# Two-layer attention kernel: first queries stored early, a two-home search, a shared sum late in layer 0, and layer 1's first inputs prepared in layer 0

## The chip, the cores and the metric

The kernel runs on one core of one Trainium2 chip. The metric is the device time of one execution in microseconds (us). A core has five engines with queues of their own, executed in order: TensorE (PE, its weight loads shown as PEld), VectorE (DVE), ScalarE (ACT), GpSimd (POOL) and SyncE (SP), which here issues every DMA. They meet in semaphores.

## The reference

Layer 0 is an attention block over 8 images of 512 channels and 32x32 pixels, layer 1 a second one with a Mish network. Cut to what matters:

```python
# layer 0, per image
xf = (x * cw[:, :, None, None]).reshape(B, C, N).transpose(0, 2, 1)      # gated x
Q, K, V = (heads_split(xf @ W.T + b) for W, b in ((Wq, bq), (Wk, bk), (Wv, bv)))   # 8 heads of 64
scores = Q @ K.T / d ** 0.5
w = softmax(scores + (1 - mf * mf.T) * NEG, axis=-1)                     # mask from a 7x7 grid
y = layernorm(xf + (w @ V) @ Wo.T + bo, gamma, beta)
# layer 1, on layer 0's result x
q, k, v = conv1x1(x, Wq) + PE, conv1x1(x, Wk) + PE, conv1x1(x, Wv)       # 8 heads, 32 wide keys
qk = softmax(q @ k.T * scale, axis=2)
out = conv1x1(mish(conv1x1(qk @ v, W1, b1)), W2, b2) + x
```

Products in which precision counts are made of three: high times high, high times low, low times high, where "high" is the value rounded to the matmul's type and "low" what is left.

## The kernel before

`layer0` handles an image in S = 32 steps: four pairs of heads, eight key tiles each. The image loop has three kinds of pass over these steps: "first" (first image's attention), "full" (six passes in a hardware loop: one image's attention, the image before's projection and normalization, the next image's preparation) and "last" (the last image's attention, no next one). A step makes, for both heads j of the pair, the scores of a key tile in `ps_t` on PE (L676, L677), their exponential in one of three `prob` buffers on ACT (L887), on POOL the running sum of the exponentials in `zacc[j]` (`collect`, L1375 for a pair's first tile and L1378), and on PE their weighting of the values (`weigh`, L711). For the pair ahead, PE also makes plain scores in `ps_s` (`search`, L695), of which DVE takes row maxima (L1201): two or three tiles in most steps, none in a pair's first and last step, and none at all in the last pair, which has no pair ahead. At a pair's end PE adds up `zacc` over partitions (`sums`, L719, waiting for the sum counter `zacc_ok`); ACT and POOL invert, SP spreads the inverse with eight DMAs (`spread_inverse`), and POOL multiplies the kept result with it (`divide`, L1411).

Before "first" stands a preamble. DVE and ACT split the weights into high and low; PE makes the first queries and keys (units q = 0 to 7: two halves each of queries and keys of pairs 0 and 1, L585) and four value units, with the sixteen search tiles of pair 0 between the last units (`PRE_SEARCH`). ACT writes a unit's high part in `sh[q % 2]` (L874), DVE its low part in `sl[q % 2]`, and SP stores both to DRAM (`store_qk`, L324), from where `load_first_operands` (L336), `load_second_queries` and `load_second_keys` bring them back by head. With two buffers ACT evicts unit q + 2 only when the stores of unit q have landed. In SP's order the preamble's stores of split weights (L496), the mask (28 DMAs, L376), the reload of weights, the value weights and the output weights stand ahead of `store_qk(-1, 0)`. A search tile waits until DVE has reduced the one before it, since `ps_s` holds one.

Layer 0's tail projects (L800), normalizes (`finish`, L967) and stores the last image. SP then waits until these stores and all stores of split layer 1 weights have landed, and the block ends for all engines together. `layer1` begins with loads of its first weights `wqk`, image 0 of layer 0's result into `xl` (four DMAs), constants (`vecs`, `pos`, `bv`) and value weights (2 MB into `mish`). ACT makes `xh` (L2005), POOL `xl` less `xh` (L2256), PE two query-key units and the value units 0 and 1 (L1792), DVE adds bias and position in `full` (L2103; it waits for the constants, L2232), ACT and DVE split that in `high` (L1987) and `low`, and SP copies these in 24 DMAs to `qs` and `ks`, for which the first scores wait (L1773). The value units 2 to 7 follow in steps 0 to 5 of layer 1's own "first" pass. Unlike in layer 0, DVE's maxima (L2082) are taken of the scores themselves.

## Time and profile before

| | |
|---|---|
| median of 3 runs | 3863.88 us (3862.81 to 3867.01) |
| profiled execution | 3864.68 us, span 3862.9 us |
| busy: PE, DVE, ACT, POOL | 95%, 55%, 50%, 49% of the span |
| granted TensorE clock, mean | 0.979 of full |
| layer 0 ends, layer 1 starts at | about 2291 and 2297 us into the span |

Times in rows count from the span's start. The page gives the busy share of each engine, a strip of 40 slices and the costliest groups; the timeline gives instructions in order, with the idle time before each and what released it in square brackets; the windows view gives busy times in chosen stretches. An engine that is busy 99% in a stretch sets its length; where PE falls below that, the release in brackets says who does.

### The profile page before, as it was taken

How to read it: one execution, taken by the hardware profiler on the slowest of the kernel's cores; microseconds unless marked ns; L12 is line 12 of the kernel's file. 1: busy time of each engine (PE TensorE's matmuls, PEld its weight loads, DVE VectorE, ACT ScalarE, POOL GpSimd, SP SyncE). 2: the span in 40 equal slices, each digit the busy share in tenths (PEclk: the TensorE clock that was granted, in tenths of full speed). 3: DMA queues.
4: the chain of work that ended last, by engine and by line, in shares of the span. 5: the costliest groups of instructions: out<-in, count | busy, mean ns of one | idle time of the engine just before them, and what ended most of it. 6: DMA issues, size and time to landing. Idle time of an engine off the chain costs nothing. (4 is left out here: it accounts for less than half of the span.)

```text
span 3862.9 us, 49410 instructions
## 1 busy us (share of the span) xinstructions
PE 3663.4 (95%) x14840; PEld 2134.0 (55%) x14840; DVE 2133.4 (55%) x2742; ACT 1949.2 (50%) x2831; POOL 1895.8 (49%) x1023
## 2 busy tenths in 40 slices
PE   4889999999999999999999768999999999999997
PEld 3546555556566565565565324455555555555554
DVE  4454463543644644635533225686868686868676
ACT  1233445454454454454544533575757575757565
POOL 0366687687687786886877830031313030303030
PEclk7999999999999999999999889999999999999999
DMA  6354535444454556354454123345444454636352
GB/s 213 89 152 143 172 102 161 154 128 154 135 178 124 141 155 182 98 166 154 126 154 110 46 95 87 82 127 159 137 148 148 137 174 119 196 102 200 98 159 90
DMA packets 250134, 530.42 MB, mean 137 GB/s; under 512 B 45264, under 2 KB 51024, under 8 KB 247792
## 3 DMA queue, kind: packets, MB, share of 16 engines
q1 hardware_dynamic: 249840, 526.82, 46.2%
q8 instruction: 146, 2.39, 0.3%
q14 instruction: 148, 1.21, 0.1%
HBM read 326.65 MB, written 115.34 MB: 114 GB/s over the span
## 5 line engine op out<-in xcount | busy, mean ns | idle before, releaser
L1378 POOL TENSOR_TENSOR zacc<-zacc,prob 128x1024 f32<-128x1024 f32 x448 | 1071.2, 2396 | 275.0 <-ACT prob L887 274.4
L887 ACT ACTIVATE prob<-ps_t 128x1024 f32<-128x1024 f32 x512 | 524.9, 1025 | 1011.9 <-PE ps_o L711 502.9
L1201 DVE TENSOR_REDUCE nmax<-ps_s 128x1 f32<-128x1024 f32 x512 | 626.4, 1224 | 737.4 <-PE ps_s L695 736.6
L1953 ACT ACTIVATE prob<-ps_s,nmax 128x1024 f32<-128x1024 f32 x512 | 569.6, 1113 | 505.7 <-DVE nmax L2082 502.9
L2082 DVE TENSOR_REDUCE nmax<-ps_s 128x1 f32<-128x1024 f32 x512 | 602.5, 1218 | 230.0 <-PE ps_s L1773 214.8
L1785 PE MATMUL ps_o<-prob,vs 128*64 128x512 f32 x2048 | 499.6, 609 | 5.2 <-DVE vs L2093 4.5
L711 PE MATMUL ps_o<-prob,vt 128*64 128x512 f32 x2048 | 501.4, 611 | 1.1 <-ACT prob L887 1.1
L676 PE MATMUL ps_t<-qa,ka 128*128 128x512 f32 x1024 | 459.3, 449 | 29.9 <-ACT prob L887 19.6
L677 PE MATMUL ps_t<-qb,kb 70*128 70x512 f32 x1024 | 409.3, 400 | 0.0
L695 PE MATMUL ps_s<-ka,qa 128*128 128x512 f32 x1024 | 351.7, 425 | 33.4 <-DMA ka<-mask_rows 21.0
L2261 POOL TENSOR_TENSOR al<-stage,ah 128x1024 fp32r<-128x1024 f32 x32 | 76.1, 2378 | 602.7 <-ACT ah L2001 602.7
L585 PE MATMUL ps_f<-x0h,wqk 128*128 128x512 f32 x960 | 344.8, 400 | 3.8 <-DMA wqk<-split_qk_weights 2.2
L676 PEld LDWEIGHTS ps_t<-qa,ka 128*128 128x128 f32 x1024 | 195.3, 191 | 237.0 <-issue 151.1
L1773 PE MATMUL ps_s<-qs,ks 128*128 128x512 f32 x1024 | 285.9, 397 | 29.1 <-ACT prob L1953 21.1
L695 PEld LDWEIGHTS ps_s<-ka,qa 128*128 128x128 f32 x1024 | 180.9, 191 | 196.7 <-DVE nmax L1201 135.6
L711 PEld LDWEIGHTS ps_o<-prob,vt 128*64 128x64 f32 x2048 | 125.0, 137 | 245.8 <-issue 229.3
L1785 PEld LDWEIGHTS ps_o<-prob,vs 128*64 128x64 f32 x2048 | 124.9, 136 | 245.8 <-issue 222.4
L1375 POOL TENSOR_TENSOR zacc<-prob,ones 128x1024 f32<-128x1024 f32 x64 | 119.9, 1894 | 263.1 <-PE ps_s L719 134.5
L1773 PEld LDWEIGHTS ps_s<-qs,ks 128*128 128x128 f32 x1024 | 189.2, 189 | 97.7 <-ACT prob L1953 46.5
L677 PEld LDWEIGHTS ps_t<-qb,kb 70*128 70x128 f32 x1024 | 196.2, 192 | 48.8 <-issue 15.3
L585 PEld LDWEIGHTS ps_f<-x0h,wqk 128*128 128x128 f32 x960 | 181.4, 189 | 61.0 <-issue 11.7
L630 PE MATMUL ps_f<-attn,wo 128*128 128x512 f32 x448 | 210.5, 592 | 0.0
(236 smaller groups left out, 5311.0 us busy)
## 6 DMA issues: line engine op xcount, KB each, us to landing
wm<-split_weights SPq DMA_DIRECT2D x114, 512.0 KB, 4.4
split_queries_keys<-sh SPq DMA_DIRECT2D x128, 256.0 KB, 2.0
split_queries_keys<-sl SPq DMA_DIRECT2D x128, 256.0 KB, 2.2
wqk<-split_qk_weights SPq DMA_DIRECT2D x60, 512.0 KB, 4.3
xraw<-in_x SPq DMA_DIRECT2D x8, 2048.0 KB, 7.6
qa<-split_queries_keys SPq DMA_DIRECT2D x32, 512.0 KB
ka<-split_queries_keys SPq DMA_DIRECT2D x32, 512.0 KB
qb<-split_queries_keys SPq DMA_DIRECT2D x32, 512.0 KB
```

The costliest lines, as they stand in the source:

```text
L585: mm = pe.matmul(dst, w, m, start=c == 0 and n == 0, stop=c == CC - 1 and n == 2)
L676: pe.matmul(halves(ps_t, g), ka[v][:, j, own], halves(qa[v][:, j], g), start=True, stop=False)
L677: mm = pe.matmul(halves(ps_t, g), kb[0:D + 6, j, own], halves(qb[v][0:D + 6, j], g), start=False, stop=True)
L695: mm = pe.matmul(halves(ps_s, g), qa[v][:, j, own], halves(ka[v][:, j], g), start=True, stop=True)
L711: mm = pe.matmul(halves(ps_o[D * j:D * j + D], g), vt[:, t, u * P + D * j:u * P + D * j + D], halves(prob[SLOT[2 * s + j]], g), start=t == ...
L887: act.activation(prob[SLOT[i]][:], ps_t[:], ACT.Exp).then_inc(exp_ok, 1)
L1201: dve.tensor_reduce(nmax[:, at:at + 1], ps_s[:], AX_X, ALU.max, negate=True).then_inc(max_ok, 1)
L1378: pool.tensor_tensor(zacc[j][:], zacc[j][:], prob[SLOT[2 * s + j]][:], ALU.add).then_inc(zacc_ok, 1)
L1773: mm = pe.matmul(halves(ps_s[j], g), ks[j][:, t * P:(t + 1) * P], halves(qs[u % 2][j], g), start=True, stop=True)
L1785: mm = pe.matmul(halves(ps_o[D * j:D * j + D], g), vs[:, t % 2, j, :], halves(prob[SLOT[2 * s + j]], g), start=t == 0, stop=t == NT - 1)
L1953: act.activation(prob[SLOT[i + j]][:], ps_s[j][:], ACT.Exp, bias=nmax[:, n:n + 1], accum_out=zsum[:, n:n + 1]).then_inc(exp_ok, 1)
L2082: dve.tensor_reduce(nmax[:, n:n + 1], ps_s[j][:], AX_X, ALU.max, negate=True).then_inc(max_ok, 1)
```

## The change

There are four parts.

1. In the preamble SP stores the query halves 0 and 1 right after the mask, ahead of the second half of the split weights, and 2 and 3 right after these; then it loads pair 0's operands, and only after that the units 4 to 7 are stored, weights reloaded, and value and output weights moved.
2. In pair 0's search the odd tiles use `ps_t`, so that PE may run one tile ahead of DVE.
3. In the "last" pass DVE sums head 2 (j = 1) of pairs 2 and 3 (steps 16 to 31), with a counter of its own, `zvec_ok`. Who waited for one count waits for the counter of the engine that sums (`collected`); `sums` on PE now waits twice in every pair. DVE sums step s - 1 at the start of its step s.
4. SP loads layer 1's first image and first weights in the end of layer 0 (`next_xl`, `next_wqk`, kept above the layers' own tiles), ACT makes `xh` and DVE `xl` there. The waits for layer 0's last stores move behind layer 1's first copies. In layer 1 the value weights are loaded ahead of `bv`, value units 2 and 3 are made ahead of the first scores, and 4 to 7 in steps 0 to 3.

```diff
@@ layer0, preamble of SP
-                for i in range(4):
...
-                    if i == 1:
-                        store_mask(0)
+                for i in range(2):
+                    store_weights(i)
+                store_mask(0)
+                for q in range(2):
+                    store_qk(-1, q)
+                for i in range(2, 4):
+                    store_weights(i)
+                for q in range(2, 4):
+                    store_qk(-1, q)
+                for i in range(2):
+                    sp.wait_ge(qd_out[i], 65)
+                load_first_operands(0, 0, 448)
+                load_second_queries(0)
+                sp.wait_ge(ones_ok, 1)
+                for g in range(NH):
+                    load_second_keys(0, g)
+                for q in range(4, 8):
+                    store_qk(-1, q)
                 sp.wait_ge(w0_out, 8 * 16)
                 for which in range(2):
                     load_wqk(2, which)
...
@@ layer0, end of SP
+                for g in range(NH):
+                    sp.wait_ge(y_out[g], (B - 1) * 16 + 1)
+                for c in range(CC):
+                    sp.dma_start(next_xl[:, c, :].bitcast(F32), y[0, :, c, :]).then_inc(x_in, 16)
                 spread_inverse(B * PAIRS - 1)
+                sp.wait_ge(ws_out, B * PAIRS * 16 + 1)
+                sp.wait_ge(nrm_ok, (B - 1) * UNITS)
+                sp.dma_start(next_wqk[:].rearrange("p a h b n -> p a (h b n)").bitcast(F32),
+                             w_sl[0:2].rearrange("a p n -> p a n")).then_inc(wq_in[0], 16)
                 for g in range(NH):
                     sp.wait_ge(fin_ok, (B - 1) * UNITS + g * CC + CC)
                     store_y(B - 1, g)
-                for g in range(NH):
-                    sp.wait_ge(y_out[g], B * 16 + 1)
-                sp.wait_ge(ws_out, B * PAIRS * 16 + 1)
@@ layer0, search on PE (and the same choice of home on DVE)
-                    wait(pe, max_ok, it * TILES + i)
+                    first = isinstance(it, int) and it == 0
+                    wait(pe, max_ok, it * TILES + i - first)
-                        mm = pe.matmul(halves(ps_s, g), qa[v][:, j, own], halves(ka[v][:, j], g), start=True, stop=True)
+                        mm = pe.matmul(halves(ps_t if first and i % 2 else ps_s, g), qa[v][:, j, own], halves(ka[v][:, j], g), start=True, stop=True)
@@ layer0, who sums
+        BY_VECTOR = {"first": set(), "full": set(), "last": set(range(16, S))}
...
+                def collect(kind, mb, s):
+                    if s % NT == 0:
+                        wait(dve, z_ps, mb * PAIRS + PAIRS + s // NT)
+                    else:
+                        collected(dve, kind, mb, 2 * s - 1)
+                    dve.wait_ge(exp_ok, mb * 2 * S + 2 * S + 2 * s + 2)
+                    if s % NT == 0:
+                        dve.tensor_scalar(zacc[1][:], prob[SLOT[2 * s + 1]][:], 1.0, None, ALU.mult).then_inc(zvec_ok, 1)
+                    else:
+                        dve.tensor_tensor(zacc[1][:], zacc[1][:], prob[SLOT[2 * s + 1]][:], ALU.add).then_inc(zvec_ok, 1)
@@ layer0, end of ACT and DVE
+                for c in range(CC):
+                    act.activation(xh[:, c, :], next_xl[:, c, :].bitcast(F32), ACT.Identity).then_inc(xh_ok, 1)
                 place(B * PAIRS - 1, PAIRS - 1)
...
+                    dve.tensor_tensor(next_xl[:, c, :], next_xl[:, c, :].bitcast(F32), xh[:, c, :].bitcast(F32),
+                                      ALU.subtract).then_inc(xl_ok, 1)
@@ layer1
-        V_PLACE = {"first": {**{m - 2: m for m in range(2, NT)}, **V_AT}, "full": {-1: NT - 1, **V_AT},
+        V_PLACE = {"first": {**{m - 4: m for m in range(4, NT)}, **V_AT}, "full": {-1: NT - 1, **V_AT},
-                load_wqk(0)
-                load_x(0)
                 for dst, src in ((vecs, vec), (pos, pe_d)):
                     sp.dma_start(dst[:], src).then_inc(const_in, 16)
+                load_wv()
                 sp.dma_start(bv[:], bv_d.partition_broadcast(P)).then_inc(const_in, 16)
-                load_wv()
+                for c in range(CC):
+                    sp.sem_inc(x_in[c], 16)
+                sp.sem_inc(wqk_in, 16)
...
+                for g in range(NH):
+                    sp.wait_ge(y_out[g], B * 16 + 1)
+                for m in (2, 3):
+                    pe.wait_ge(v_ok, m - 1)
+                    values(ps_f[m % 2][:], -1, m)
```

## Rows read from the trace of the kernel before

**Rows 1.** Windows: stretch, its length, busy time (x instructions) per engine, clock, DMA share, GB/s

```profile
42.00:60.00 18.00, 0.61 (x3) 0.18 (x1) 0.00 (x0) 0.00 (x0) 0.00 (x0) 0.65 0.83 302
540.00:810.00 270.00, 267.20 (x1092) 156.13 (x1092) 129.73 (x143) 128.37 (x168) 203.67 (x106) 1.00 0.49 145
2150.00:2237.00 87.00, 67.73 (x227) 28.62 (x227) 11.31 (x10) 47.33 (x61) 83.72 (x46) 0.88 0.15 48
2302.00:2310.00 8.00, 3.06 (x6) 1.66 (x6) 0.53 (x1) 4.23 (x4) 6.26 (x3) 0.50 1.03 386
```

**Rows 2.** Timeline of SP in the preamble: start, length, line, DMA

```profile
29.33 9.64 SPq L376 DMA_DIRECT2D mask_rows<-wide  x28
...
39.02 0.90 SPq L496 DMA_DIRECT2D split_qk_weights<-ka  x2
...
52.87 0.69 SPq L324 DMA_DIRECT2D split_queries_keys<-sh  x1
...
65.71 1.34 SPq L336 DMA_DIRECT2D qa<-split_queries_keys  x2
```

**Rows 3.** Timeline of ACT and PE in the preamble, idle time before and its release

```profile
60.09 0.69 ACT L874 ACTIVATE sh<-ps_f,vecs 128x512 fp32r<-128x512 f32 x1 [22.24 <-DMA split_queries_keys<-sl]
...
85.33 0.69 ACT L874 ACTIVATE sh<-ps_f,vecs 128x512 fp32r<-128x512 f32 x1 [15.88 <-DMA split_queries_keys<-sl]
...
79.74 1.22 PE L695 MATMUL ps_s<-ka,qa 128*128 128x512 f32 x2 [9.65 <-DMA ka<-mask_rows]
...
123.76 0.77 PE L676 MATMUL ps_t<-qa,ka 128*128 128x512 f32 x1 [3.23 <-DMA qb<-nrow_low]
```

**Rows 4.** Groups of instructions, 79 to 121 us: busy, mean ns, idle before; one of them

```profile
L1201 DVE TENSOR_REDUCE nmax<-ps_s 128x1 f32<-128x1024 f32 x16 | 19.6, 1224 | 20.8 <-PE ps_s L695 20.8
...
100.46 1.23 DVE L1201 TENSOR_REDUCE nmax<-ps_s 128x1 f32<-128x1024 f32 x1 [0.82 <-PE ps_s L695]
```

**Rows 5.** Groups of the whole span: a DVE subtraction of two SBUF tiles, 128x1024

```profile
L2152 DVE TENSOR_TENSOR xl<-xl,xh 128x1024 fp32r<-128x1024 f32 x21 | 25.5, 1216 | 0.5 <-ACT xh L2005 0.5
```

**Rows 6.** Timelines of POOL and DVE in a "full" pass

```profile
494.48 8.04 POOL L1378 TENSOR_TENSOR zacc<-zacc,prob 128x1024 f32<-128x1024 f32 x3
...
495.01 2.95 DVE L1172 SCALAR_TENSOR_TENSOR x0l<-xq,cw_new,x0h 128x1024 fp32r<-128x1024 f32 x1
```

**Rows 7.** Groups of POOL's instructions in the last pair, 2184 to 2237 us

```profile
L1378 POOL TENSOR_TENSOR zacc<-zacc,prob 128x1024 f32<-128x1024 f32 x14 | 32.8, 2365 | 0.1
```

**Rows 8.** Timeline of PE and ACT in the "last" pass and in layer 0's tail

```profile
2183.47 1.30 PE L719 MATMUL ps_s<-zacc,ones 128*32 128x512 f32 x8 [2.97 <-POOL zacc L1378]
...
2235.97 5.42 PE L800 MATMUL ps_f<-attn,wo 128*128 128x512 f32 x12
...
2256.69 1.15 ACT L917 ACTIVATE attn<-stage,vecs 128x1024 f32<-128x1024 f32 x1 [10.15 <-POOL stage L1411]
...
2286.36 5.03 ACT L967 ACTIVATE y_last<-y_last,vecs,gam 128x512 f32<-128x512 f32 x7
```

**Rows 9.** Timeline of PE, DVE and ACT at layer 1's start

```profile
2306.24 0.77 PE L1792 MATMUL ps_f<-xh,wqk 128*128 128x512 f32 x1 [23.97 <-POOL xl L2256]
...
2309.47 1.30 DVE L2232 TENSOR_SCALAR nb<-vecs 128x4 f32<-128x4 f32 x1 [12.84 <-DMA bv<-in_bv]
...
2319.61 0.72 ACT L1987 ACTIVATE high<-full,qk_scale 128x512 fp32r<-128x512 f32 x1 [3.19 <-DVE full L2103]
...
2332.10 2.05 PE L1773 MATMUL ps_s<-qs,ks 128*128 128x512 f32 x4 [7.86 <-DMA ks<-low]
```

**Rows 10.** Timeline of DVE: maxima of steps with a value unit, then of steps without

```profile
2371.41 2.36 DVE L2082 TENSOR_REDUCE nmax<-ps_s 128x1 f32<-128x1024 f32 x2 [1.64 <-PE ps_s L1773]
...
2377.17 2.36 DVE L2082 TENSOR_REDUCE nmax<-ps_s 128x1 f32<-128x1024 f32 x2 [1.64 <-PE ps_s L1773]
...
2402.67 2.35 DVE L2082 TENSOR_REDUCE nmax<-ps_s 128x1 f32<-128x1024 f32 x2
...
2406.70 2.35 DVE L2082 TENSOR_REDUCE nmax<-ps_s 128x1 f32<-128x1024 f32 x2
```

More of the change, by code:

```diff
@@ L713, in weigh, with sums @@
                     mm.then_inc(o_ps, 1)
-                def sums(it):
-                    pe.wait_ge(zacc_ok, it * TILES + TILES)
+                def sums(kind, mb, u):
+                    for j in range(2):
+                        collected(pe, kind, mb, 2 * (u * NT + NT - 1) + j)
                     for n in range(4):
@@ L769, in step @@
                             pe.wait_ge(sez_ok, mb + 3)
-                        sums(it - 1)
+                        if u:
+                            sums(kind, mb, u - 1)
+                        else:
+                            sums("full", mb - 1, PAIRS - 1)
                 pe.wait_ge(wsp_in, 16)
@@ L885, in exps @@
                     wait(act, o_ps, mb * S + S + before // 2 + 1)
-                    wait(act, zacc_ok, mb * 2 * S + 2 * S + before + 1)
+                    if not (kind == "first" and before < 0):
+                        collected(act, kind, mb, before)
                     act.activation(prob[SLOT[i]][:], ps_t[:], ACT.Exp).then_inc(exp_ok, 1)
@@ L1226, in step @@
                         evict(kind, mb, prev)
+                    if s - 1 in BY_VECTOR[kind]:
+                        collect(kind, mb, s - 1)
+                    elif s == 0 and S - 1 in BY_VECTOR["full"] and kind != "first":
+                        collect("full", mb - 1, S - 1)
                     if prepare and s == EXCITE_AT:
@@ L1367, in collect @@
                     t = s % NT
[L1368 removed]
+                    if j and s in BY_VECTOR[kind]:
+                        return
                     if t == 0:
@@ L1580, in layer1 @@
         for kind in KINDS:
-            had = {"first": [("v", 0), ("v", 1)], "full": [("v", 6), ("v", 7)], "last": [("v", 6), ("v", 7)]}[kind]
+            had = {"first": [("v", 2), ("v", 3)], "full": [("v", 6), ("v", 7)], "last": [("v", 6), ("v", 7)]}[kind]
             count = 0
```

80 lines of the change are left out of this document (44 added, 36 removed).

## Prediction

> **What bounds the kernel now.** I read the windows first. In the loops PE is the bound: busy 267.2 of 270 us in a "full" pass [rows 1]. Nothing of the change shortens PE's work there, so what it can gain lies where PE stands still, and what is won there carries to the end, because every later stage hangs on the one before and on no fixed time. Three such places show. In the preamble PE does 0.6 us of work in 18 us [rows 1]. In the second half of the "last" pass PE falls to 67.7 of 87 us while POOL is busy 83.7 [rows 1]. At the seam of the layers PE waits 24 us for POOL's split of layer 1's first input [rows 9]. The timelines then say what is waited for in each: the landing of stores, the sum of exponentials, and a chain of loads and splits.
>
> **Start, stores.** SP issues the mask for 9.6 us from 29.3, the second half of the weights from 39.0, then waits for their landing, reloads, and stores unit 0 only at 52.9; so ACT evicts unit 2 at 60.1, after 22.2 us of idling on that store [rows 2, 3]. Pair 0's operands are issued at 65.7, when unit 3 has landed, and PE starts its search at 79.7, 14.0 us later [rows 2, 3]. After: the mask ends at 39.0, units 0 and 1 are made by then, and four stores of about half a microsecond to issue go out until 41. Four weight stores follow (issue to about 44.6, at the old pace), and units 2 and 3, whose eviction has been possible since about 42.5. In the queue from 39.5 on that is 1 MB of queries, 2.1 MB of weights and 1 MB of queries again, 4.2 MB. The old stretch 42 to 60, also stores and loads, moved 302 GB/s [rows 1], which makes 14 us, so landing at 53; at the 386 GB/s of another stretch [rows 1] it is 11 us, so 50 to 51. I take 52 for the issue of the operands. The 14.0 us from there are the same loads in the same order, so the search starts at 66: 13.7 us earlier. If the stores crawl, at 200 GB/s, the gain is about 6. What was moved behind (four stores, two reloads, the value and output weights) is about 4 MB, some 14 us of DMA after unit 7; it lies beside a search that lasts 30 us, and SP is wanted next only for the maxima after it. If that cover were gone, the maxima would wait their turn.
>
> **Start, search.** From the first search tile to the first scores it takes 44.0 us [rows 3]. DVE reduces 19.6 us of these and idles 20.8 for PE [rows 4], since PE and DVE take turns in one home. With two, each of the four value units costs PE 12 matmuls and three tiles of two, 18 matmuls at 267.2/1092 = 0.245 us [rows 1], 4.4 us, so 17.6 for the last twelve tiles; DVE's 12 x 1.22 = 14.7 is below it. The old pace there was a turn of 0.82 + 1.23 = 2.05 us for each [rows 4], 24.6. That saves 7. The first four tiles stand among units 6 and 7; there ACT waits for the stores of unit 4, which land at 85.3 [rows 3], 5.6 us after the search began, and they keep their place behind the operands. I give 2.5 there: DVE may no longer stall PE, but the eviction still does. So 9.5 in all (4 to 12), and 23 for the start.
>
> **Last pass.** Of pair 3's 16 sums of about 2.37 us [rows 7], 8 leave POOL: 18.9 us. But they aren't free on DVE. A sum has two SBUF inputs, alone 1.22 us on DVE [rows 5]; and beside POOL such an instruction waits. At 495.01, half a microsecond into a POOL sum, a DVE instruction of that kind takes 2.95; it ends about 1.1 us after that sum must have ended, and the three POOL sums in a row take 8.04 [rows 6] instead of 3 x 2.37 = 7.1. So the two exclude each other, and whoever waits goes next. The price of the 8 sums to POOL is then 8 x 1.22 = 9.8, and what is left is 9.1 in the last pair, of which the chain scores, exponential, scores in the single `ps_t`, with ACT's other work in it, takes some back: 7.
>
> That rule stands in the Trainium skill too: "SBUF — State Buffer", section "Who interferes with whom", says that a DVE instruction with two SBUF inputs and a GpSimd instruction that reads SBUF exclude each other, the later one standing for the whole of the earlier. Row and rule agree on the exclusion; what they leave open is how often the two meet.
>
> In pair 2 DVE has three maxima in most steps, and its sum stands ahead of them. Going around with 0.245 a matmul: a tile 0.5, its maximum 1.3 with the handoff, then DVE's sum 1.2, under which PE makes the next tile, that tile's maximum 1.3, a tile 0.5, the weighting of eight matmuls 2.0, and the next step's turn begins: 6.8 to 6.9 us a step. Before, the 87 us from 2150 hold twelve steps, 7.2 each, with POOL busy [rows 1]. So pair 2 gains nothing; I take a loss of 1, for one collision in its steps. At its end `sums` waits 3.0 us for POOL [rows 8]; POOL has one sum less ahead of `divide` there: 2 gained. Together 8 for the last pass (between a loss of 3 and 12). The first product of the tail comes at 2236.0, released by `divide` [rows 8], and moves with it.
>
> **Seam.** ACT's four `xh` and DVE's four `xl`, each priced at a DVE subtraction's 1.22, take 4.9 us per engine. ACT idles 10.2 us just before 2256.7 [rows 8] and DVE has nothing until the products: I cost them at nothing. SP now waits for the stores of image 6 and issues four loads ahead of `spread_inverse`; that is needed only after `sums`, whose products begin at 2236, and SP has nothing else there. If the loads were late, `divide` and `xh` would be, one for one.
>
> Before: ACT ends at 2291.4 (call it F); the block ends with the landing of the last store; DVE starts to wait at 2309.47 - 12.84 = F + 5.2, and has the constants at F + 18.1; PE begins at F + 14.9; the second `high` is begun at F + 28.2, and from there SP's copies lead to the first scores at F + 40.7 [rows 8, 9]. After: no landing is waited for, so layer 1 begins at about F + 1.3 and PE, after SP's five DMA issues, at F + 4.5. Its 24 matmuls at the low clock, 0.43 to 0.5 us each (6 take 3.06 [rows 1]), end by F + 15, the first twelve by F + 10. The constants are the rival: `bv` now stands behind 2.1 MB of value weights, and all of it behind the last store: about 1 + 0.5 + 2.1 + 0.3 = 3.9 MB at 386 GB/s [rows 1] is 10 us, so F + 12. Then full, high, low, full, four instructions of about 0.75 with their handoffs, and the second `high` at F + 15.7, 12.5 earlier (9 at 302 GB/s; 14 if the constants come sooner). Two value units leave steps of 5.76 us, which then take the 4.03 of steps without one [rows 10]: 3.5, and they find room in the wait of 7.9 us before the first scores [rows 9]. Seam: 16 (6 to 18).
>
> **Small edits.** The second wait in `sums` is in every pair. It is passed when the first is, so I give it nothing, at most the 2.8 us that PE idles in a whole pass [rows 1], 0.7 a pair. The moved store waits have no one behind them but the copies' successors.
>
> **The sum.** 23 + 8 + 16 = 47 from the profiled execution's 3864.68 us gives 3817.7; that run lies 0.8 above the median, so 3817.
>
> **Rivals.** (a) DVE and POOL collide in most steps: each of DVE's sums in pair 2 waits a whole POOL sum, 2.36, in five steps, so pair 2 loses 11 instead of 1. The row at 495.01 speaks for it; against it, that POOL, with one sum less, waits for ACT when DVE gets there. The time: 3864 - 37 = 3827. The Trainium skill's rule, in the section named, is this one taken at its full length. (b) The start gives half: stores or mask hold the queue and the eviction of unit 6 holds DVE as before: 23 becomes 12, so 3828. (c) The seam doesn't do what it says: the constants behind the value weights land as late as before relative to F (200 GB/s makes it F + 20), and the seam gives 6: 3827. (d) Slower: the second wait in `sums` breaks PE's run in each of 32 pairs. It decides from 47/32 = 1.5 us each; at 2 us it would be 64 against 47, 3881. For it speaks only that PE has no slack in the loops; against it, that PE's idling in a pass is 2.8 us over four sums with one such wait already.
>
> **How the numbers follow.** Forecast 62%, (a) 14%, (b) 12%, (c) 8%, (d) 4%. A measurement of this kernel tells 0.2%, about 8 us, from no change. Forecast and (a) to (c) are all faster by far more; 1% is left for several of them together and a loss besides. Faster 95%, same 1%, slower 4%. The range: the gains' upper ends, 26 + 12 + 18, would make 3808, and I stop at 3806; below, (a), (b) or (c) alone make 3827 or 3828, and two shortfalls in part 3835.
>
> **What would show it.** In the profile after: the operands' issue near 52 and the first search tile near 66; DVE's maxima of the last twelve tiles with little idling, first scores near 100. DVE's sums in pairs 2 and 3 of 1.2 to 3.6 us, mostly near 1.2 if I am right on pair 2; steps there still near 7; `divide` some 8 us earlier relative to the pass. At the seam ACT's `xh` inside the wait ahead of its last `place`; constants about 12 us after F, first scores about 28 after it. I am wrong if operands are issued after 56, if pair 2's steps exceed 8 us, or if PE idles in the loops.

## The result, and the profile after

The changed kernel takes 3823.03 us (median of 4, 3821.17 to 3826.03) beside 3864.31 us of the kernel before (3862.81 to 3867.01): a ratio of 0.9889, 95% interval 0.9877 to 0.99. The forecast was 3817, from 3806 to 3835. The profiled execution took 3824.07 us, its span is 3821.8 us, and the granted clock was 0.986 on average (0.979 before). So 41.3 us were gained where the sum said 47.

**The start.** Timeline of SP in the changed kernel's preamble (start, length, line, transfer), the lines that answer to [rows 2]:

```profile
29.21 9.63 SPq L393 DMA_DIRECT2D mask_rows<-wide  x28
38.89 0.36 SPq L341 DMA_DIRECT2D split_queries_keys<-sh  x1
...
51.73 1.34 SPq L353 DMA_DIRECT2D qa<-split_queries_keys  x2
```

Timelines of ACT and PE there, with the idle time before each and what ended it, to be laid beside [rows 3]:

```profile
42.78 0.69 ACT L910 ACTIVATE sh<-ps_f,vecs 128x512 fp32r<-128x512 f32 x1 [5.19 <-DMA split_queries_keys<-sl]
...
71.33 0.69 ACT L910 ACTIVATE sh<-ps_f,vecs 128x512 fp32r<-128x512 f32 x1 [18.91 <-DMA split_queries_keys<-sl]
...
65.75 1.22 PE L727 MATMUL ps_s<-ka,qa 128*128 128x512 f32 x2 [11.95 <-DMA ka<-mask_rows]
...
100.74 0.76 PE L707 MATMUL ps_t<-qa,ka 128*128 128x512 f32 x1 [3.23 <-DMA qb<-nrow_low]
```

Unit 2 leaves ACT at 42.78 instead of 60.09, the operands are issued at 51.73 instead of 65.71, and the search follows 14.02 us behind them as it did before. First tile to first scores is 34.99 us (44.02 before). DVE's maxima, which were one group of sixteen with 20.8 us of idling [rows 4], are two groups now, one for each home (groups of DVE's instructions, 65 to 98 us: busy, mean ns, idle before):

```profile
L1255 DVE TENSOR_REDUCE nmax<-ps_s 128x1 f32<-128x1024 f32 x8 | 9.8, 1221 | 15.2 <-PE ps_s L727 15.2
L1255 DVE TENSOR_REDUCE nmax<-ps_t 128x1 f32<-128x1024 f32 x8 | 9.7, 1218 | 2.5 <-PE ps_t L727 2.5
```

The 17.7 us of idling are not all of the search: most of it lies ahead of the very first tile, while the operands land, in both kernels (timelines of DVE, the kernel before, then the changed one):

```profile
81.00 1.22 DVE L1201 TENSOR_REDUCE nmax<-ps_s 128x1 f32<-128x1024 f32 x1 [10.77 <-PE ps_s L695]
```

```profile
67.01 1.23 DVE L1255 TENSOR_REDUCE nmax<-ps_s 128x1 f32<-128x1024 f32 x1 [13.81 <-PE ps_s L727]
```

Among the tiles DVE waited 10.0 us for PE's next one before, and waits 3.9 now.

**The last pass.** Timeline of DVE in pairs 2 and 3, the sums that came to it:

```profile
2099.68 6.56 DVE L1245 TENSOR_SCALAR zacc<-prob 128x1024 f32<-128x1024 f32 x1 [4.27 <-ACT prob L924]
...
2120.06 1.22 DVE L1247 TENSOR_TENSOR zacc<-zacc,prob 128x1024 f32<-128x1024 f32 x1
...
2143.39 2.24 DVE L1247 TENSOR_TENSOR zacc<-zacc,prob 128x1024 f32<-128x1024 f32 x1
```

Eight of the fourteen additions take 1.22 to 1.40 us and six take 1.56 to 2.78. The first sum of pair 2, which is no addition but a copy times one, takes 6.56. What this left of the stretch that [rows 1] showed with POOL busy 83.7 of 87 us is seen in the windows (length, busy time and count of PE, weight loads, DVE, ACT, POOL, then clock, DMA share, GB/s):

```profile
2150.00:2210.00 60.00, 47.23 (x167) 19.72 (x167) 20.69 (x12) 39.70 (x52) 41.13 (x23) 0.91 0.19 63
```

POOL is busy for two thirds of it. Timelines of PE and ACT at the end of the pass and in the tail, to be laid beside [rows 8]:

```profile
2162.99 1.06 PE L752 MATMUL ps_s<-zacc,ones 128*32 128x512 f32 x8
...
2209.01 5.42 PE L836 MATMUL ps_f<-attn,wo 128*128 128x512 f32 x12 [1.05 <-ACT attn L954]
...
2219.47 3.88 ACT L1113 ACTIVATE x_high<-x_low 128x1024 fp32r<-128x1024 f32 x4
2229.76 1.15 ACT L954 ACTIVATE attn<-stage,vecs 128x1024 f32<-128x1024 f32 x1 [6.41 <-POOL stage L1476]
...
2259.44 5.03 ACT L1004 ACTIVATE y_last<-y_last,vecs,gam 128x512 f32<-128x512 f32 x7
```

`sums` of pair 2 no longer waits for POOL (2.97 us before), and ACT's four instructions for layer 1's first x lie inside its wait ahead of the last `place`, which shrank from 10.15 to 6.41 us, by about their 3.88.

**The seam.** ACT ends at 2264.47 here; that is F. Timelines of PE, DVE and ACT behind it, the lines that answer to [rows 9]:

```profile
2269.17 0.80 PE L1859 MATMUL ps_f<-x_high,first_w 128*128 128x512 f32 x1 [13.82 <-SPq L1786]
...
2278.18 0.17 DVE L2301 TENSOR_SCALAR nb<-vecs 128x4 f32<-128x4 f32 x1 [12.17 <-DMA bv<-in_bv]
...
2281.49 0.72 ACT L2057 ACTIVATE high<-full,qk_scale 128x512 fp32r<-128x512 f32 x1 [1.67 <-DVE full L2172]
...
2293.89 1.15 PE L1840 MATMUL ps_s<-qs,ks 128*128 128x512 f32 x4 [1.90 <-DMA ks<-low]
```

PE begins at F + 4.7 (F + 14.9 before), the constants are there at F + 13.7 (18.1), the second `high` starts at F + 17.0 (28.2), and the first scores at F + 29.4 (40.7). The wait of 7.86 us before those scores is filled with the two moved value units and is 1.90 now. The two steps that these units leave are short (DVE's maxima, 4.04 us from one to the next where it was 5.76 [rows 10]):

```profile
2337.32 2.35 DVE L2151 TENSOR_REDUCE nmax<-ps_s 128x1 f32<-128x1024 f32 x2
...
2341.36 2.35 DVE L2151 TENSOR_REDUCE nmax<-ps_s 128x1 f32<-128x1024 f32 x2
```

**One ruler for all kernels.** The exponentials are the same 512 in each layer and each kernel, so their starts in the trace divide a run into stretches that can be compared to a tenth of a microsecond, which the times themselves can't. The table gives, in us, the start of layer 0's first exponential; from its 17th to its 481st (the loops, up to the last pass's pair 2); pair 2; pair 3, to the start of its last exponential; from there to layer 1's first (tail and seam); and six exponentials of layer 1's first pass, where the value units were. The last column is the median of the times.

| kernel | first | loops | pair 2 | pair 3 | seam | six | time |
|---|---|---|---|---|---|---|---|
| before | 125.84 | 1927.5 | 59.6 | 56.4 | 101.6 | 17.28 | 3864.31 |
| changed | 102.83 | 1929.1 | 62.9 | 46.5 | 90.9 | 13.77 | 3823.03 |
| changed, once more | 103.26 | 1930.9 | 60.9 | 48.4 | 91.2 | 13.78 | 3824.55 |
| one home | 112.52 | 1930.6 | 61.1 | 49.0 | 91.1 | 13.77 | 3833.01 |
| old order of stores | 116.06 | 1927.7 | 61.5 | 47.4 | 91.1 | 13.77 | 3838.74 |
| sums on POOL alone | 102.66 | 1930.4 | 59.4 | 56.2 | 90.1 | 13.77 | 3831.23 |
| no seam | 102.51 | 1924.8 | 60.9 | 48.4 | 103.2 | 17.28 | 3837.06 |
| DVE in pair 3 only | 103.52 | 1930.9 | 59.7 | 46.5 | 91.3 | 13.77 | 3820.36 |
| first sums on POOL | 102.97 | 1928.9 | 60.6 | 46.5 | 91.2 | 13.77 | 3821.29 |
| bias rows first | 102.14 | 1929.9 | 61.0 | 49.3 | 87.7 | 13.77 | 3821.39 |
| DVE in every pass | 103.08 | 1969.2 | 63.2 | 48.2 | 91.4 | 13.77 | 3867.15 |
| every pass, behind the searches | 101.94 | 1983.4 | 69.6 | 47.6 | 91.0 | 13.78 | 3897.24 |
| pair 3 only, bias rows first | 103.78 | 1924.8 | 58.6 | 47.8 | 89.1 | 13.76 | 3828.47 |
| behind the searches, bias rows first | 103.91 | 1929.0 | 71.0 | 46.9 | 87.7 | 13.78 | 3824.45 |

From the two top lines: the start gave 23.0, the loops took 1.6 back, pair 2 lost 3.3 and pair 3 gained 9.8, tail and seam gained 10.6 and the value units 3.5. Layer 1's rest lost 1.1, and with 0.1 from the first sixteen exponentials the sum is the 41.1 us of the spans, to 0.1. The runs of the table come from four sets, in which the kernel before took 3864.31, 3866.1, 3864.86 and 3864.84 us, so the last column can carry some 2 us from that alone. In what follows a pass has the steps 0 to 31, two exponentials to a step and eight steps to a pair.

### The profile page after: what moved, and what is told of

It is laid out like the page before. It is cut to its first block and busy times, and to the rows that moved or that the text cites. A ratio compares the mean times of both kernels' runs of the same rounds, so it can differ in the third digit from the quotient of the medians.

```text
span 3821.8 us, 49967 instructions
## 1 busy us (share of the span) xinstructions
PE 3656.2 (96%) x14840; PEld 2130.8 (56%) x14840; DVE 2171.0 (57%) x2762; ACT 1949.0 (51%) x2831; POOL 1853.8 (49%) x1003
## 3 DMA queue, kind: packets, MB, share of 16 engines
q1 hardware_dynamic: 249840, 526.82, 46.9%
q8 instruction: 146, 2.39, 0.3%
q14 instruction: 150, 1.22, 0.1%
## 5 line engine op out<-in xcount | busy, mean ns | idle before, releaser
L1443 POOL TENSOR_TENSOR zacc<-zacc,prob 128x1024 f32<-128x1024 f32 x434 | 1037.8, 2395 | 281.3 <-ACT prob L924 281.3
L707 PE MATMUL ps_t<-qa,ka 128*128 128x512 f32 x1024 | 458.3, 448 | 28.4 <-ACT prob L924 17.7
L616 PE MATMUL ps_f<-x_high,wqk 128*128 128x512 f32 x960 | 344.8, 400 | 2.5 <-DVE sl L1227 1.1
L708 PEld LDWEIGHTS ps_t<-qb,kb 70*128 70x128 f32 x1024 | 195.7, 191 | 48.4 <-issue 15.2
L616 PEld LDWEIGHTS ps_f<-x_high,wqk 128*128 128x128 f32 x960 | 181.5, 189 | 59.3 <-issue 8.6
```

The costliest lines, as they stand in the source:

```text
L616: mm = pe.matmul(dst, w, m, start=c == 0 and n == 0, stop=c == CC - 1 and n == 2)
L707: pe.matmul(halves(ps_t, g), ka[v][:, j, own], halves(qa[v][:, j], g), start=True, stop=False)
L708: mm = pe.matmul(halves(ps_t, g), kb[0:D + 6, j, own], halves(qb[v][0:D + 6, j], g), start=False, stop=True)
L1443: pool.tensor_tensor(zacc[j][:], zacc[j][:], prob[SLOT[2 * s + j]][:], ALU.add).then_inc(zacc_ok, 1)
```

## The experiments

The theory to be tested was the sum of the prediction, part by part; its rivals were that parts overlap, that a part's gain comes from another part, and that the second wait or the collisions eat it. Four kernels undo one part each, four look for the price of DVE's sums and of the constants, and the last four try the mends together and the theory that came out of these.

**One home.**

```diff
-                    wait(pe, max_ok, it * TILES + i - first)
+                    wait(pe, max_ok, it * TILES + i)
                     for g in range(NH):
-                        mm = pe.matmul(halves(ps_t if first and i % 2 else ps_s, g), qa[v][:, j, own], halves(ka[v][:, j], g), start=True, stop=True)
+                        mm = pe.matmul(halves(ps_s, g), qa[v][:, j, own], halves(ka[v][:, j], g), start=True, stop=True)
...
-                    home_of = ps_t if isinstance(it, int) and it == 0 and i % 2 else ps_s
+                    home_of = ps_s
```

> The changed kernel with the first search back in one home (ps_s alone), all else as changed. Theory: DVE and PE take turns again on each of the first 16 tiles, so the 8 us to 10 us that the sum gave to the second home come back: 3823 + 9.5 = 3832.5 us, first exponential near 112 instead of 102.8. Rival: with the operands early, something else (the operands' landing, the evictions in DVE's queue) sets the search's pace, and one home costs no more than 5 us: at most 3828.

Measured: 3833.01 us (3825.13 to 3836.46); first exponential at 112.52, 9.7 us later. Its group of maxima is one of sixteen again (DVE, 65 to 109 us):

```profile
L1255 DVE TENSOR_REDUCE nmax<-ps_s 128x1 f32<-128x1024 f32 x16 | 19.6, 1223 | 23.8 <-PE ps_s L727 23.8
```

That is the theory's figure to 0.2 us, closer than it can be known: the eleven kernels with the changed preamble have their first exponential anywhere from 101.94 to 103.91. From the first tile to the first scores it takes 42.80 us here and 33.41 to 35.08 in those eleven, so the second home is worth 7.7 to 9.4 of the search, and the rival's bound of 5 us falls.

**The old order of stores.**

```diff
-                for q in range(2):
-                    store_qk(-1, q)
                 for i in range(2, 4):
                     store_weights(i)
-                for q in range(2, 4):
-                    store_qk(-1, q)
...
                 for o in range(CC):
                     sp.dma_start(wo[:, o], w_out[o]).then_inc(wo_in, 16)
+                for q in range(4):
+                    store_qk(-1, q)
```

> The changed kernel with SP's first queue in its old order (weights and wo ahead of the queries' stores and of the first operands), two homes kept. Theory: the two parts of the start add, and the order is worth the 13.7 us of the sum: 3823 + 13.7 = 3836.7, first exponential near 116.5. Rival: the two gains overlap (a late search that runs at two homes gets other work's slack), and the old order costs 8 us or less: 3831.

Measured: 3838.74 us (3830.48 to 3848.75); first exponential at 116.06, 13.2 us later. SP's timeline in it:

```profile
53.90 0.46 SPq L341 DMA_DIRECT2D split_queries_keys<-sh  x1
...
66.75 1.34 SPq L353 DMA_DIRECT2D qa<-split_queries_keys  x2
```

The operands go out 15.0 us later than in the changed kernel, and 13.2 of that arrive at the first exponential; the search is 33.34 us long here, 1.65 shorter than in the changed kernel. With the 9.7 of the run before that is 22.9, the 23.0 of both together: the parts add, as far as a start that scatters by 2 us can tell, and the rival's 8 us falls.

**Sums on POOL alone.**

```diff
-        BY_VECTOR = {"first": set(), "full": set(), "last": set(range(16, S))}
+        BY_VECTOR = {"first": set(), "full": set(), "last": set()}
```

> The changed kernel with no sums on VectorE: POOL takes all of them in the last pass. Theory: the exponentials' lead over the kernel before grew by 6.6 us between the starts of pair 2 and the end of pair 3, all of it by DVE's sums, so 3823 + 6.6 = 3829.6 (3828 to 3831). Rival: the sums only moved a wait that the tail would have covered anyhow, since projection and seam run after it: 3825 or less. The opposite rival: pair 2's collisions cost more than pair 3 saves: below 3822.

Measured: 3831.23 us (3829.06 to 3834.32). Pairs 2 and 3 take 59.4 and 56.2 us, as in the kernel before; all that the pass lost and won there is DVE's sums. The time is 8.2 us longer, a little outside the theory's range, and both rivals fall. But its seam is 0.8 us shorter than the changed kernel's: the tail doesn't get the whole of the pass's gain, because its first product stands 4.1 us behind the last exponential with DVE's sums and 2.9 without them, here and in the kernel before.

**No seam.** The kernel before with the hunks of the start and of the sums, and none of these:

```diff
-                for c in range(CC):
-                    sp.dma_start(next_xl[:, c, :].bitcast(F32), y[0, :, c, :]).then_inc(x_in, 16)
...
-                for c in range(CC):
-                    act.activation(xh[:, c, :], next_xl[:, c, :].bitcast(F32), ACT.Identity).then_inc(xh_ok, 1)
...
-                for m in (2, 3):
-                    pe.wait_ge(v_ok, m - 1)
-                    values(ps_f[m % 2][:], -1, m)
```

> The kernel before with the start and VectorE's sums as changed, and without anything of the seam (next x, weights, value units, order of constants as before). Theory: the seam is worth what the traces show from layer 0's last exponential to layer 1's first plus the value units, 11.3 + 3.4 = 14.7 us: 3837.7. Rival: part of the seam's gain came from the divide that DVE's sums bring forward and not from the seam's own lines; then taking them away costs only about 8 us: 3831.

Measured: 3837.06 us (3834.6 to 3839.24). From layer 0's last exponential to layer 1's first it takes 103.2 us, 12.3 more than the changed kernel, and the six exponentials 17.28 instead of 13.77. PE's and DVE's timelines show the old chain:

```profile
2274.50 0.77 PE L1843 MATMUL ps_f<-xh,wqk 128*128 128x512 f32 x1 [24.04 <-POOL xl L2307]
...
2277.68 1.35 DVE L2283 TENSOR_SCALAR nb<-vecs 128x4 f32<-128x4 f32 x1 [12.83 <-DMA bv<-in_bv]
```

The seam's own lines are worth 12.3 + 3.5 = 15.8 us, a little more than I had expected of this run; the rival, that DVE's sums had brought half of it, falls.

**Bias rows ahead of the value weights.**

```diff
+                sp.dma_start(bv[:], bv_d.partition_broadcast(P)).then_inc(const_in, 16)
                 load_wv()
-                sp.dma_start(bv[:], bv_d.partition_broadcast(P)).then_inc(const_in, 16)
```

> The changed kernel with layer 1's bias rows (bv) loaded ahead of its 2 MB of value weights instead of behind them. Theory: in the changed kernel's trace the vector constants are ready at 2278.18, 12.17 us after VectorE's last work and 1.6 us behind the last query/key matmul (2276.54), released by bv; without that wait the first full runs at about 2273 and the second at the last matmul's end, so the copies start at 2278.1 rather than 2282.24; the value matmuls then hold the first scores until about 2291 instead of 2293.89. Gain 3 us: 3820. Rival: the value weights, landing later, hold the value matmuls, and the first scores stay where they are: 3823.

Measured: 3821.39 us (3818.87 to 3824.87; ratio 0.9888, 0.9871 to 0.9904). DVE and PE in it, where ACT ends 0.8 us later than in the changed kernel:

```profile
2274.04 0.17 DVE L2301 TENSOR_SCALAR nb<-vecs 128x4 f32<-128x4 f32 x1 [7.21 <-DMA bv<-in_bv]
...
2279.44 0.71 PE L1859 MATMUL ps_f<-mish,x_high 128*128 128x512 f32 x2 [1.17 <-DMA mish<-split_weights]
...
2291.48 1.17 PE L1840 MATMUL ps_s<-qs,ks 128*128 128x512 f32 x4 [0.71 <-DMA ks<-low]
```

The constants come 4.1 us earlier though the stretch began later, PE now waits 1.17 us for the value weights, and the seam is 87.7 us, 3.2 less. The theory's 3 us are there on the trace; in the time, 1.6 us between two medians whose ranges overlap, they can't be told.

**DVE's sums in pair 3 only.**

```diff
-        BY_VECTOR = {"first": set(), "full": set(), "last": set(range(16, S))}
+        BY_VECTOR = {"first": set(), "full": set(), "last": set(range(24, S))}
```

> The changed kernel with VectorE's sums in pair 3 alone (steps 24 to 31), not in pair 2. Theory: pair 2's loss (3.3 us in the changed kernel's trace, 1.3 to 1.9 in the runs without one home, without the old order and without the seam) goes; the lead between exponentials 480 and 496 stays within 0.3 us. Rival: POOL then enters pair 3 with the backlog it had before (the sums of pair 2 waited 2.97 us for it), and pair 3 gains 5 us instead of 7.4 to 9.8. By the theory alone 3821; by both 3822 to 3824.

Measured: 3820.36 us (3818.8 to 3821.01; ratio 0.9882, 0.9866 to 0.9899). Pair 2 takes 59.7 us, as before; pair 3 46.5. The rival falls: pair 3 gains its full 9.8 without any help in pair 2. The time agrees with the theory but isn't told from the changed kernel's.

**The pairs' first sums on POOL.**

```diff
-        BY_VECTOR = {"first": set(), "full": set(), "last": set(range(16, S))}
+        BY_VECTOR = {"first": set(), "full": set(), "last": set(range(17, 24)) | set(range(25, S))}
```

> The changed kernel with POOL making each pair's first sum of head 2 (a copy times one) and VectorE only the seven additions behind it, in both pairs. Theory: the first sum is what hurts in pair 2: on VectorE it lasted 6.56 us against 1.22 of an addition beside an idle POOL, and pushed the center operations behind it; without it the lead between exponentials 480 and 496 falls by 1 us or less, and the time is 3821.5. Rival: POOL is then the late one at the first steps of both pairs, and the time is 3823 or more.

Measured: 3821.29 us (3819.63 to 3829.4). Pair 2 takes 60.6 us, a loss of 1.0 against 1.3 to 1.9 in the runs that have the first sum on DVE and no other loss there. So the 6.56 us cost little: the steps 16 to 18, in which that copy lies, take 25.3 to 26.7 us in the six runs that have it in the last pass alone, 25.7 here and in the kernel before. The theory's cause falls, its bound of 1 us is just met, and the times don't tell it from the rival. What stays is one step, the seventh of pair 2 (step 22), 0.8 us longer in every run with sums there ahead of the searches.

**DVE's sums in every pass.**

```diff
-        BY_VECTOR = {"first": set(), "full": set(), "last": set(range(16, S))}
+        BY_VECTOR = dict.fromkeys(("first", "full", "last"), set(range(16, S)))
```

> The changed kernel with VectorE's sums in pairs 2 and 3 of all eight passes, not of the last alone. Theory: where POOL's sums aren't what a pass waits for, VectorE's collisions with POOL are all that is left; if each of the other seven passes loses what pair 2 lost here (1.3 to 3.3 us), the time is 3832 to 3846. Rival: the earlier passes wait for TensorE and hide it: 3823.

Measured: 3867.15 us (3858.43 to 3875.7), 44 more than the changed kernel and two to five times the price that I had taken from pair 2; the rival, that the earlier passes hide it, falls. The loops show where: of about 6 us a pass (4.7 to 7.3), 4.7 are lost in the steps 19 to 22 and 1.35 in 27 and 28, the same to 0.04 us in each of six passes. Windows of the steps 19 to 22 of one pass, first of the changed kernel, then of this one:

```profile
529.48:561.53 32.05, 32.05 (x135) 20.49 (x134) 17.55 (x17) 14.90 (x21) 27.88 (x17) 1.00 0.44 137
```

```profile
533.33:570.08 36.75, 33.08 (x135) 20.25 (x134) 23.91 (x21) 14.92 (x22) 24.72 (x14) 1.00 0.39 119
```

PE, which never stood still there, now does for 3.67 us, though DVE is busy for only 23.91 of 36.75. DVE's timeline of one such step:

```profile
551.03 0.75 DVE L1227 SCALAR_TENSOR_TENSOR sl<-ps_f,bqs,sh 128x512 fp32r<-128x512 f32 x1 [0.95 <-ACT sh L910]
551.70 2.33 DVE L1247 TENSOR_TENSOR zacc<-zacc,prob 128x1024 f32<-128x1024 f32 x1
553.95 1.21 DVE L1255 TENSOR_REDUCE nmax<-ps_s 128x1 f32<-128x1024 f32 x1
```

The addition stands between the eviction and the first maximum, for which PE's next search tile waits (timeline of PE in the same step):

```profile
555.22 0.73 PE L727 MATMUL ps_s<-ka,qa 128*128 128x512 f32 x2 [1.31 <-DVE nmax L1255]
```

Four such waits, one in each step, make up the 3.67 us. An addition of 1.21 us cost its step 1.13, one of 1.27 cost 0.92, one of 2.33 cost 1.58: the greater part of each goes to PE, collision or not. That is another theory than the collisions: the place in the queue.

**Every pass, behind the searches.** The same, with the addition moved:

```diff
-                    if s - 1 in BY_VECTOR[kind]:
-                        collect(kind, mb, s - 1)
...
                     if tiles[2] is not None:
                         search(it + 1, tiles[2])
+                    if s - 1 in BY_VECTOR[kind]:
+                        collect(kind, mb, s - 1)
```

> VectorE's sums in pairs 2 and 3 of every pass, as in the run that lost 44 us by it, but each addition behind the third search of its step. That run lost 4.7 of its 5.9 us a pass in the steps 19 to 22, where an addition of 1.21 to 2.33 us stood between the eviction and the search's reduction, and TensorE stood still for 3.7 us of 36.8. Theory of the place: TensorE's turns no longer wait for it, a pass loses 1 us or less, and the time is 3823 to 3830. Rival, the collisions: the same additions still hold VectorE and POOL for as long, a pass still loses 3 us or more, and the time is 3844 or more.

Measured: 3897.24 us (3889.09 to 3898.57), worse than ahead of the searches. The theory falls as stated: a pass loses 6.8 to 9.2 us and not 1 or less. The rival's bounds are met, but not by its cause, since 91 of the 112 additions take less than 1.25 us here (73 with the addition ahead), and the steps tell the two apart. Steps 19 and 20 take 7.82 and 8.03 us, as in the changed kernel (7.82 and 8.04), where the run before took 8.95 and 8.96; so the place was what they lost by. Others lose more: 1.6 to 2.6 us in step 26 and 2.8 in step 30. ACT's timeline in step 26 shows by what:

```profile
599.34 1.02 ACT L924 ACTIVATE prob<-ps_t 128x1024 f32<-128x1024 f32 x1 [5.83 <-DVE zacc L1247]
```

The exponential waits for the buffer that the addition must have read. The sum has two deadlines, the next search behind it in DVE's queue and the buffer's reuse. Which one hurts differs from step to step: in 19, 20 and 22 the place behind costs nothing, in 26 and 30 the place ahead costs 0.4 us at most, and in 21 and 28 both cost (1.6 and 0.9 us ahead, 1.1 and 0.9 behind). A place chosen for each step was not tried.

**Behind the searches in the last pass alone, with the bias rows first.** The move just shown and the load order, with these sums:

```diff
-        BY_VECTOR = {"first": set(), "full": set(), "last": set(range(16, S))}
+        BY_VECTOR = {"first": set(), "full": set(), "last": set(range(17, 24)) | set(range(25, S))}
```

> The changed kernel with the bias rows ahead, POOL making each pair's first sum of head 2, and in both pairs VectorE's addition behind the third of a step's searches instead of ahead of the first. Theory of the place in the queue: pair 2's loss of 0.83 us at step 22, which every run with sums there showed, is the addition that stands ahead of the search which TensorE waits for; behind it the step falls back to 7.05 us, and the time is 3817. Rival, the collision: the loss comes from POOL being held in that step, wherever the addition stands; it stays, and the time is 3818 or more.

Measured: 3824.45 us (3822.47 to 3826.4). Pair 2 takes 71.0 us instead of 60.6, by the same wait, 0.5 to 2.0 us in each of the steps 19 to 22, and by a clock that fell to 0.82, 0.84 and 0.69 in 19, 21 and 22 (timeline of ACT, then the window of step 22):

```profile
2149.93 1.02 ACT L924 ACTIVATE prob<-ps_t 128x1024 f32<-128x1024 f32 x1 [2.04 <-DVE zacc L1247]
```

```profile
2149.93:2160.86 10.93, 9.48 (x25) 4.14 (x27) 4.68 (x5) 2.75 (x3) 5.82 (x4) 0.69 0.01 1
```

So the moved addition is no mend for step 22, and whether that step's 0.8 us is the place or the collision stays open: the new wait hides it.

**The changed kernel once more** (the same file, on the chip of the last four).

> The changed kernel once more, as the measure for the three beside it: 3823, the same by every theory; on the trace, the lead over the kernel before at exponential 480 within 1.5 us of 21.5, as far as the drift of the loops is chance.

Measured: 3824.55 us (3819.43 to 3825.55). The time is as expected, the lead at exponential 480 is not: 19.3 us, outside 1.5 of 21.5, of which the loops took 1.8. Pair 2 loses 1.3 instead of 3.3 and pair 3 gains 8.0 instead of 9.8, so those figures vary from one execution to the next, and their sum less between these two: 6.7 and 6.6.

**Pair 3 only, with the bias rows first.** The two edits:

```diff
-        BY_VECTOR = {"first": set(), "full": set(), "last": set(range(16, S))}
+        BY_VECTOR = {"first": set(), "full": set(), "last": set(range(24, S))}
...
-                load_wv()
                 sp.dma_start(bv[:], bv_d.partition_broadcast(P)).then_inc(const_in, 16)
+                load_wv()
```

> The changed kernel with both mends that looked worth something alone: VectorE's sums in pair 3 only, and the bias rows ahead of the value weights. Theory: they touch different stages and add, about 2.4 us (last pass gains near 9 instead of 6.6) and 3.1 us (from layer 0's last exponential to layer 1's first, 88 us instead of 91): 3817.5. Rival: the bias rows' gain is a matter of when the stores of y end, and the earlier end of the pass uses it up: 3820.

Measured: 3813.72 us in the profiled execution, but 3826.51 to 3830.62 in the three others; ratio 0.9904 (0.9889 to 0.9919), beside 0.9893 (0.9877 to 0.9908) of the changed kernel on the same chip. On the trace both mends are there (pairs 2 and 3 take 106.4 us instead of 109.3, the seam 89.1 instead of 91.2). In the time they aren't: both expectations are missed, and no trace shows where the three longer executions spent their 13 to 17 us. No kernel here is shown to beat the changed one.

## Why the prediction was right, and where its steps were off

**Start: right, to its parts.** 23.0 us against 23. The operands were issued at 51.73 (52 forecast), the search began 14.02 us later as the old rows said, and the two parts alone are worth 13.2 and 9.7 (13.7 and 9.5). That 23 was met to the tenth is luck: in the eleven kernels with this preamble the same figure runs from 21.9 to 23.9, with the operands issued at 51.5 to 54.0. The landing of 4.2 MB at the pace of the old stretch was a good guide. So was the reservation about the first tiles: unit 6 is evicted at 71.33 after an idle of 18.91 us, with the search under way. One reading behind the sum was wrong: of the 20.8 us that DVE idled [rows 4], 10.8 lay ahead of the first tile and had nothing to do with turns in one home. The saving had been worked out from the turns of 2.05 us and not from this figure, so the sum did not suffer: 9.0 us between the first tile and the first scores, 9.5 forecast. Rival (b) falls.

**Last pass: right in direction, the forecast too large by 2.6.** I gave pair 2 a loss of 1, the transition 2 and pair 3 a gain of 7. In seven runs with these sums and without the moved addition or the sums in every pass pair 2 lost 1.0 to 3.3, and pair 3 gained 7.1 to 9.9. The gain of the exponentials is 6.6 instead of 8 (5.7 to 8.9 in the seven runs), and only 5.4 of it reaches the tail's first product, which came 118.9 us after the start of pair 2 before and 113.5 now. So 1.4 were missed in the pass, within what the runs differ by, and 1.1 behind its last exponential, which every run with these sums shows and which the prediction had at nothing. Before, PE's product stood 2.9 us behind it, now 4.1 us, and the prediction took the product to be released by `divide` already. The line in [rows 8] shows no wait: PE came to it straight from its own weighting. Now it waits 1.05 us for ACT's `place`, and POOL's `divide` and that `place` are the chain. The collisions are as the prediction read them from [rows 6]: eight additions hardly wait, and where two instructions meet the addition takes up to 2.8. Rival (a), with a loss of 11 in pair 2, falls. But the forecast held only for this pass. The run with the sums in every pass shows that the same additions cost about 6 us where PE's turns depend on DVE's next instruction. The count of 6.8 to 6.9 us for a step of pair 2 with the sum in it lies just under the 7.02 to 7.04 that steps 20 and 21 take with it and without, and PE is busy for 5.8 to 5.9 of these; in a "full" pass the same steps are PE's from end to end. One sign of being wrong did come, steps of pair 2 over 8 us: step 17 took 11.92, 18 8.45 and 19 8.68. It was badly chosen, since step 17 had taken 12.39 and 18 7.98 in the kernel before, and 19 is at 7.15 in most other runs and was held by the clock here, as the last section shows.

The Trainium skill, "SBUF — State Buffer", "Who interferes with whom", says that a `tensor_scalar` can enter a mode that takes both ports and so stands against GpSimd too. The trace agrees: the first sum is of that kind. It took 0.69 us at 2165.51 in the run with pair 3 alone, where POOL's instruction came 0.05 us behind it and lasted 2.40 instead of 1.89, and 2.39 and 6.56 us in the changed kernel, where POOL's came first.

**Seam: right, its size off by 1.** 11.3 us were gained between F and the first scores where I gave 12.5, and these come at F + 29.4 instead of about 28. The step that missed is the constants: F + 13.7 instead of F + 12. I had 3.9 MB at 386 GB/s; they took 1.7 us longer than that. With the bias rows ahead they were there at 2274.04, about F + 8.8, which shows that the value weights in front of them were what they waited for. That they were not later is why rival (c) falls. The value units gave the 3.5 that [rows 10] promised. What I cost at nothing cost nothing: `xh` took 3.88 us of a wait of 10.3, and SP's `spread_inverse` was issued at 2220.95 with the four loads long out.

**The second wait: nothing.** Rival (d) asked for 1.5 us in each of 32 pairs. The loops took 1927.5 us before and 1924.8 to 1930.9 in the ten kernels that have both waits and the old loops. The kernel without the seam, which has them, is the fastest of all there with another one. In the changed kernel PE is busy for 268.15 of the 270 us of [rows 1].

**What became of the 6 us between 47 and 41.** 2.6 were the last pass, 0.7 tail and seam (11.8 gained from the first product to layer 1's first exponential and 3.5 by the value units, of 16), 1.6 the loops, 1.1 layer 1's rest. The last two lie within what one kernel's executions differ by: the changed kernel once more was 6.6 us shorter in layer 1's rest and 1.8 longer in the loops.

## What to carry to other kernels

Work that moves to an idle engine is priced by what stands behind it in that engine's queue and by when its input buffer is wanted back, not by the engine's busy share: the same additions gained 6.6 us in the pass where POOL's sums were the bound and lost about 6 a pass where PE's next tile waited for DVE's next maximum. Where a chain is rebuilt so that a landing is no longer waited for, look at once at the order of the loads that are left: a small constant behind a large transfer became the bound, and moving it was worth 3 us of 91. Compare by stretches between events that both kernels share; two mends of 2 to 3 us each were plain there and invisible in medians that move by 5.

## What the runs showed of the hardware that I had not expected

**A DVE copy waited out four POOL instructions.** The first sum began at 2099.68 and ended at 2106.24. POOL ran four instructions back to back over it and first stood idle at 2105.69 (timeline of POOL):

```profile
2099.01 1.27 POOL L1465 TENSOR_TENSOR ssq<-ssq,sq 128x512 f32<-128x512 f32 x1
2100.25 1.88 POOL L1440 TENSOR_TENSOR zacc<-prob,ones 128x1024 f32<-128x1024 f32 x1
2102.10 1.26 POOL L1465 TENSOR_TENSOR ssq<-ssq,sq 128x512 f32<-128x512 f32 x1
2103.33 2.36 POOL L1443 TENSOR_TENSOR zacc<-zacc,prob 128x1024 f32<-128x1024 f32 x1
2107.02 1.28 POOL L1482 TENSOR_TENSOR zc<-zc,zq 128x512 f32<-128x512 f32 x1 [1.33 <-ACT zq L946]
```

The prediction said that whoever waits goes next. For the additions that holds: the one at 2143.39 took 2.24 and got in between two POOL instructions, the later of which then took 2.25 instead of its usual 1.28:

```profile
2143.26 1.28 POOL L1465 TENSOR_TENSOR ssq<-ssq,sq 128x512 f32<-128x512 f32 x1 [0.99 <-ACT sq L971]
2144.51 2.25 POOL L1494 TENSOR_TENSOR yt<-yt,scale 128x512 f32<-128x512 f32 x1
...
2150.29 1.28 POOL L1494 TENSOR_TENSOR yt<-yt,scale 128x512 f32<-128x512 f32 x1
```

No addition in any run took more than 3.43. The copy of the same size did not get in until POOL had nothing more to do, and took 6.56 or 6.57 at this place in all seven runs that have it there. Yet that is no rule for the copy. In the six "full" passes of the run with the sums in every pass it came while POOL was at one instruction with the next queued behind it, got in between the two and took 2.18 or 2.19; POOL's next one was held instead, 1.72 for its usual 1.28 (timelines of DVE and POOL in one pass):

```profile
514.83 2.18 DVE L1245 TENSOR_SCALAR zacc<-prob 128x1024 f32<-128x1024 f32 x1
```

```profile
516.42 1.72 POOL L1465 TENSOR_TENSOR ssq<-ssq,sq 128x512 f32<-128x512 f32 x1
```

What decides which of the two happens, no run shows.

**The clock decides single steps of the last pass.** One step of pair 2 and one of pair 3 took 8.68 or 7.15 and 4.61 or 6.25 us, by the granted clock of that step. Windows of the changed kernel, then of the one with the bias rows first, whose layer 0 is the same:

```profile
2121.23:2129.91 8.68, 7.01 (x22) 3.75 (x22) 4.33 (x5) 3.46 (x6) 4.03 (x3) 0.80 0.10 32
2192.00:2196.61 4.61, 3.50 (x16) 1.61 (x14) 1.43 (x2) 2.74 (x5) 4.61 (x3) 1.00 0.33 100
```

```profile
2121.32:2128.47 7.15, 5.49 (x22) 2.90 (x22) 4.32 (x5) 3.46 (x6) 4.05 (x3) 1.00 0.14 39
2191.20:2197.45 6.25, 5.14 (x18) 1.95 (x16) 1.44 (x2) 2.74 (x5) 4.91 (x3) 0.80 0.25 74
```

At a mean of 0.80 PE works 1.5 us longer for the same 22 matmuls, with the 2.4 GHz level granted for part of the step only (in the changed kernel's step of pair 2 the 1.2 GHz level for 3.4 us, from 2122.3 on). It makes up 1.5 of the 3.3 us that pair 2 lost.

**The loops vary where the transfers fill the queue.** Of a pass's 32 steps most take the same time in every kernel with equal loops, to 0.2 us over seven passes together (23 of them); the others don't, step 9 and step 1 above all. Its window of one pass in two kernels with equal loops, the changed one once more and the one with pair 3 and bias rows:

```profile
709.34:718.60 9.26, 8.55 (x29) 4.10 (x28) 3.27 (x4) 4.39 (x6) 8.38 (x5) 1.00 1.03 274
```

```profile
706.89:715.19 8.30, 8.30 (x29) 4.18 (x28) 3.28 (x4) 4.39 (x6) 7.42 (x5) 1.00 1.03 313
```

The DMA share is 1.03 in both, and both moved about as much, 2.5 and 2.6 MB by these rates, but in the first PE waits 0.71 us for the operands' mask rows:

```profile
714.64 0.73 PE L727 MATMUL ps_s<-ka,qa 128*128 128x512 f32 x2 [0.71 <-DMA ka<-mask_rows]
```

Over seven passes step 9 and step 1 each differ by up to about 4.2 us between the eleven runs with equal loops, whose loops differ by up to 6.2 in all. In one pass, step 1 has a DMA share of 0.85 to 0.88, while steps that don't vary, 3 and 12, have 0.12 and 0.23.
